# A macaron block on eight cores: gate, up, weighting, high and low parts as separate steps in a new order, stack rows dealt out, warm-ups moved

## The chip, the cores and the metric

One Trainium2 chip, all eight cores, one launch. Each core works alone: it gets the whole input and all weights and writes one eighth of the output. The metric is the device time in microseconds of the slowest core. The kernel before takes 152.54 us, the median of three runs (152.07 to 154.27).

## What is computed

The input is x of 1024 tokens by 256. Three residual steps follow each other, each behind a layer norm without parameters:

```python
x = x + 0.5 * ffn(layernorm(x))
x = x + attention(layernorm(x))
x = x + 0.5 * ffn(layernorm(x))

def ffn(x):                                # 8 experts of width 96, top 2
    scores = einsum('bsd,ed->bse', x, w_gate_router)
    topk_scores, topk_idx = top_k(scores, 2)
    weights = sum(softmax(topk_scores)[..., None] * one_hot(topk_idx, E), axis=-2)
    gate = einsum('bsd,efd->bsef', x, w_gate_proj)
    up = einsum('bsd,efd->bsef', x, w_up_proj)
    return einsum('bsef,edf,bse->bsd', silu(gate) * up, w_down_proj, weights)

def holo_linear(x, basis, phase, amp):     # q, k, v and output projection; 64 harmonics
    return einsum('bsh,oh->bso', einsum('bsd,hd->bsh', x, basis), amp * cos(phase))
```

Attention has 16 heads of 16, every query against all 1024 keys, without a mask. The arithmetic is fp32 in and out. The same FFN weights serve the first and the last step.

## The kernel before, in words

**Tiling.** Core c gets the eight tiles of 128 tokens turned round so that its own tile is the first. It computes the first FFN for all eight tiles, since it needs keys and values of all of them; queries, the rest of attention and the last FFN only for its own tile. The eight tiles go in two blocks of four, 512 tokens each. Layer norms are numbered 0 and 1 (before the first FFN, one per block), 2 and 3 (before attention), 4 (before the last FFN).

**Products.** An fp32 product is made of three products of parts: each operand is cut into a high part (fp32r) and a low part (what is left), and high by high, high by low and low by high are added up in one bank (`product`, L873). So every operand takes two more operations: a cast to the high part, on ACT, and a subtraction for the low part, on DVE for what TensorE made (L712) and on POOL for weights (L462).

**The FFN** computes all experts densely, 768 hidden columns in six chunks of 128 (`CH`). A chunk q of a block of tokens goes through: the gate, 6 matmuls of 512 columns on PE; the up, 6 more; silu of the gate on ACT (L568); multiplication with the up product on DVE (L761); weighting with the routing weights on POOL (`weigh`, L442); its high part on ACT (`hid_hi`, L496) and its low part on DVE (`hid_lo`, L696); then the down products on PE (L981, `DOWN, block, tile, part`). Chunks 0 to 5 are of block 0, 6 to 11 of block 1. Routing is `ROUTE` (product on PE L923, copy on ACT), `TOP` (the top two, DVE L663 to L690, with transposes on PE L947) and `SPREAD` (the weights spread over the hidden columns: DVE L751, PE L892, ACT L561).

**Attention.** The residuals with the bases (`RES_Q`, `RES_KV`; parts L721 on DVE) are multiplied by amp·cos(phase) (`SINE`, `ANGLE`, `HOLO` prepare these weights on DVE and ACT) to queries, keys and values (L1020, L1012, L1031). Queries and keys are cut into three bfloat16 parts each, and SyncE's DMA queue stacks them as six groups of 16 rows: K_PARTS = (0, 0, 0, 1, 1, 2) and Q_PARTS = (0, 1, 2, 0, 1, 0), so that one product over 96 rows (`ks`, which lies in the memory of `big`, and `qs`) holds the six products of parts (L392 for keys, L399 for queries). Per head and block of keys, an item of 32: a maximum product (`MAX`, PE L1062, reduced on DVE, L791), a score product turned round with two more rows for the maximum (`SCORES`, L1084, exponential on ACT, L591), and the product with the values (`PV`, L1102). Items 0 to 15 are of block 0. `MERGE` reconciles the maxima of the two blocks; its exponential stands on ACT.

**The last FFN** is `GU2` (gate and up of the own tile, L1123), then GATE2, UP2 and HID2 on ACT, DVE and POOL, `HT` (transposes) and `DOWN2` (L1143).

**Order.** No scheduler moves anything. A list of stages is written by hand (L63 to L105), and the program of each of the five engines walks the same list and issues its own share of each stage, so one entry sets the place of that stage on every engine it uses. In the kernel before, `GU` is gate and up on PE together with the silu on ACT and the multiplication on DVE, and `HID` is weighting, high and low part together:

```python
elif st[0] == "HID":          # on POOL; hid_hi on ACT, hid_lo on DVE
    weigh(st[1])
```

The part of the list up to layer norm 3 is written out, the part for the items of attention comes from a loop in which the maxima run two groups of four heads ahead of the scores. `WARM, n, bank` issues n matmuls of the identity with itself on PE whose result nobody reads (L902); the kernel before has 30 of them at the start, some around layer norm 3, and 2 between layer norm 4 and its transposes. SyncE's queue isn't in the list: it first issues the loads of x and of the weights, then the stacks in a fixed order.

Of the kernel before, what the change touches and what calls it, by code (L numbers as in the profile page):

```python
# [36 lines left out]
def macaron_block(nc, x_in, w_gate, w_up, w_down, w_router, basis, basis_out, phase, amp, out):  # L37
# [25 lines left out]
    stages = [("STATS", 0, 0), ("STATS", 0, 1), ("STATS", 0, 2), ("LN", 0), ("SPLIT", "router", 0), ("WARM", 30, 7),  # L63
              ("SPLIT", "gate", 0), ("SPLIT", "up", 0), ("XN", 0), ("STATS", 1, 0), ("STATS", 1, 1), ("STATS", 1, 2),
              ("XT", 0), ("LN", 1), ("SPLIT", "gate", 1), ("ANGLE",), ("SPLIT", "up", 1),
              ("GU", 0, 0), ("SPLIT", "down", 0), ("SPLIT", "down", 1), ("SPLIT", "gate", 2), ("ROUTE", 0),
              ("GU", 0, 1), ("SPLIT", "up", 2), ("XN", 1), ("SPLIT", "basis", 0), ("TOP", 0), ("GU", 0, 2),
              ("XT", 1), ("SPLIT", "down", 2), ("SINE",), ("HOLO",), ("GU", 0, 3), ("SPREAD", 0), ("GU", 0, 4),
              ("HID", 0), ("ROUTE", 1), ("GU", 0, 5), ("HID", 1), ("HID", 2), ("HID", 3), ("GU", 1, 0), ("HID", 4),
              ("HID", 5), ("SPLIT", "holo", 0), ("DOWN", 0, 0, 0), ("DOWN", 0, 1, 0), ("TOP", 1),  # L70
              ("SPLIT", "basis", 1), ("SPLIT", "holo", 1), ("DOWN", 0, 0, 1), ("GU", 1, 1), ("STATS", 2, 0),
              ("DOWN", 0, 1, 1), ("SPREAD", 1), ("DOWN", 0, 2, 0), ("DOWN", 0, 2, 1), ("STATS", 2, 1),
              ("DOWN", 0, 3, 0), ("STATS", 2, 2), ("HID", 6), ("DOWN", 0, 3, 1), ("HID", 7), ("LN", 2), ("GU", 1, 2),
              ("XN", 2), ("GU", 1, 3), ("XT", 2), ("HID", 8), ("RES_Q",), ("GU", 1, 4), ("RES_KV", 0), ("QUERY",), ("HID", 9),
              ("QUERY_REST",), ("KEY", 0, 0), ("KEY", 0, 1), ("KEY_REST", 0, 0), ("GU", 1, 5),
              ("HID", 10), ("KEY_REST", 0, 1), ("HID", 11), ("SPLIT", "basis_o", 0), ("DOWN", 1, 0, 0),
              ("DOWN", 1, 1, 0), ("DOWN", 1, 0, 1), ("ONES",), ("STATS", 3, 0), ("DOWN", 1, 1, 1),
              ("DOWN", 1, 2, 0), ("STATS", 3, 1), ("DOWN", 1, 2, 1), ("STATS", 3, 2), ("WARM", 1, 2),
              ("DOWN", 1, 3, 0), ("DOWN", 1, 3, 1), ("LN", 3), ("WARM", 1, 2), ("WARM", 3, 2), ("MAX", 0),
              ("MAX", 1), ("VALUE", 0), ("MAX", 2), ("MAX", 3), ("VALUE", 1), ("WARM", 1, 2), ("XN", 3),  # L80
              ("PARTS", 0), ("MAX", 4), ("TURN_MAX", 0), ("MAX", 5), ("XT", 3), ("WARM", 2, 2), ("MAX", 6),
              ("MAX", 7), ("PARTS", 1), ("RES_KV", 1)]

    LEAD = 2
    between = {(0, 1): [("KEY", 1, 0), ("KEY", 1, 1), ("KEY_REST", 1, 0), ("KEY_REST", 1, 1)],
               (0, 2): [("VALUE", 2)], (0, 3): [("OUT_W",)], (1, 1): [("VALUE", 3)], (6, 0): [("MERGE",)]}
    for g in range(GROUPS):
        for j in range(GH):  # L90
            stages += [("SCORES", GH * g + j)]
            stages += [("MAX", GH * (g + LEAD) + j)] if g + LEAD < GROUPS else []
            stages += [("PV", g - 1, j)] if g >= 1 else []
            stages += [("TURN_MAX", g + 1)] if j == 1 and g + 1 < GROUPS else []
            stages += [("TURN_PV", g - 2)] if j == 2 and g >= 2 else []
            stages += between.get((g, j), [])
# [1086 lines left out]
```

## Time and profile before

| what | value |
|---|---|
| median of 3 runs | 152.54 us |
| the profiled execution | 152.46 us |
| its span, slowest core (core 2) | 150.7 us |
| spans of the eight cores | 149.8, 150.0, 150.7, 147.8, 147.0, 150.4, 149.5, 148.7 us |
| mean granted clock of TensorE, per core | 0.966, 0.964, 0.966, 0.977, 0.988, 0.966, 0.964, 0.977 |
| PE busy, matmuls | 130.1 us, 86% of the span |
| PE busy, weight loads (beside the matmuls) | 100.3 us, 67% |
| DVE busy | 100.6 us, 67% |
| ACT busy | 74.9 us, 50% |
| POOL busy | 47.2 us, 31% |
| DMA | 8.70 MB, mean 58 GB/s |

How to read it: the span runs from the first to the last instruction of the slowest core, and the execution's own time is 1.8 us more. Busy times are sums over the whole span and say nothing of when an engine waits. The granted clock is the share of full speed that TensorE was allowed; 1.00 is the 2.4 GHz level and 0.50 the 1.2 GHz level, and a value between them means that a stretch holds some of each. In a timeline row, the bracket gives the idle time just before the instruction and who ended it.

### The profile page before, as it was taken

The numbers are of one execution on the slowest core, as the hardware profiler recorded it, in microseconds if no ns is written. First come the engines' busy times: TensorE is split into PE (matmuls) and PEld (weight loads), VectorE is DVE, ScalarE is ACT, GpSimd is POOL, SyncE is SP. The second block draws the span as 40 slices with busy tenths as digits, with TensorE's granted clock in tenths as the row PEclk, the third lists the DMA queues.
The fourth block names the chain that finished last, engine by engine and source line by source line (L and its number), as shares of the span: only waits on it lengthen the run. The fifth ranks groups of instructions, "written<-read, shape, count | busy, mean of one in ns | idle before, by whom it ended". The sixth has DMA issues, their size and how long they took to land.

```text
span 150.7 us, 2761 instructions; the slowest of 8 cores (147.0 to 150.7 us)
## 1 busy us (share of the span) xinstructions
PE 130.1 (86%) x1018; PEld 100.3 (67%) x1018; DVE 100.6 (67%) x257; ACT 74.9 (50%) x145; POOL 47.2 (31%) x56
## 2 busy tenths in 40 slices
PE   5982999799989889978697987799799998986993
PEld 5982667577869788866597965455355555555982
DVE  0133897989498768762887298989578886145662
ACT  4005574554761133444846028588678888721230
POOL 4027199847962751630446020000000000001120
PEclk9997589999999999999999999999999999999599
DMA  3899900000500000000038994029990000000001
GB/s 82 54 264 374 322 38 4 0 2 0 139 0 4 0 2 2 9 0 0 4 90 148 123 119 55 0 61 133 123 106 1 4 0 4 0 0 0 4 0 37
DMA packets 7029, 8.70 MB, mean 58 GB/s; under 512 B 936, under 2 KB 5224, under 8 KB 7016
## 3 DMA queue, kind: packets, MB, share of 16 engines
q1 hardware_dynamic: 7016, 8.53, 31.1%
q8 instruction: 8, 0.13, 0.4%
q14 instruction: 5, 0.04, 0.1%
HBM read 4.27 MB, written 0.13 MB: 29 GB/s over the span
## 4 chain that ended last, share of the span: by engine, by line
PE 58%; DVE 15%; DMA 10%; ACT 7%; issue 4%; SPq 2%; POOL 2%; DVEq 0%; ACTq 0%
PE bank L873 21%; PE bank L981 8%; DMA many<-w_up_in 6%; PE bank L892 5%; PE bank L1102 5%; PE bank L1123 4%; PE bank L1084 4%; DMA big<-k_cut 4%; PE bank L1062 3%; DVE big L696 3%; DVE xn L653 2%; PE bank L1143 2%; ACT many L591 1%; DVE neg_max L791 1%; PE bank L1012 1%
## 5 line engine op out<-in xcount | busy, mean ns | idle before, releaser
L456 POOL TENSOR_TENSOR rstd<-var_eps,minus_half 128x4 f32<-128x4 f32 (+1 forms) x5 | 4.7, 946 | 67.1 <-DVE var_eps L638 47.5
L791 DVE TENSOR_REDUCE neg_max<-bank 128x1 f32<-128x512 f32 x32 | 21.2, 687 | 4.5 <-PE bank L1062 4.5
L591 ACT ACTIVATE many<-bank 128x512 f32<-128x512 f32 x32 | 18.9, 598 | 4.0 <-PE bank L1084 3.5
L981 PE MATMUL bank<-down_hi,big 128*128 128x256 f32 x96 | 19.0, 286 | 1.3 <-DVE big L696 1.3
L442 POOL TENSOR_TENSOR feat<-feat,route_w 128x512 f32<-128x512 f32 x12 | 17.3, 1458 | 7.6 <-ACT route_w L561 3.8
L981 PEld LDWEIGHTS bank<-down_hi,big 128*128 128x128 f32 x96 | 15.4, 188 | 2.1 <-DVE big L696 1.9
L902 PE MATMUL bank<-ident 128*128 128x128 f32 x80 | 12.3, 317 | 1.5 <-POOL minus_half L427 1.5
L1062 PE MATMUL bank<-big,qs 96*128 96x512 bf16 x32 | 11.9, 382 | 1.9 <-DVE neg_max L791 1.0
L1102 PE MATMUL bank<-many,v_mem 128*32 128x128 f32 x256 | 13.2, 284 | 0.3 <-ACT many L591 0.3
L568 ACT ACTIVATE feat<-bank 128x512 f32<-128x512 f32 x12 | 7.2, 596 | 12.8 <-PE bank L873 11.5
L981 PE MATMUL bank<-down_lo,big 128*128 128x256 f32 x48 | 13.4, 279 | 0.0
L624 DVE BATCH_NORM_STATS2 stats<-x 128x6 f32<-128x256 f32 x16 | 6.3, 419 | 10.6 <-DMA x<-x_in 10.5
L1084 PE MATMUL bank<-qs,big 98*128 98x128 bf16 x128 | 12.6, 221 | 0.5 <-ACT many L591 0.5
L761 DVE TENSOR_TENSOR feat<-feat,bank 128x512 f32<-128x512 f32 x12 | 8.1, 682 | 7.1 <-PE bank L873 7.1
L902 PEld LDWEIGHTS bank<-ident 128*128 128x128 f32 x80 | 11.7, 231 | 1.5 <-POOL minus_half L427 1.5
L1084 PEld LDWEIGHTS bank<-qs,big 98*128 98x128 bf16 x128 | 8.0, 100 | 5.1 <-issue 3.1
L892 PE MATMUL bank<-ident,xn 128*128 128x128 f32 x36 | 6.5, 315 | 5.4 <-ACT xn L520 3.3
L696 DVE TENSOR_TENSOR big<-feat,big 128x512 fp32r<-128x512 f32 x12 | 10.6, 905 | 0.1
L1102 PEld LDWEIGHTS bank<-many,v_mem 128*32 128x32 f32 x256 | 5.2, 108 | 6.9 <-issue 5.0
L496 ACT CAST big<-feat 128x512 fp32r<-128x512 f32 x12 | 7.3, 619 | 4.6 <-POOL feat L442 4.4
L892 PEld LDWEIGHTS bank<-ident,xn 128*128 128x128 f32 x36 | 4.7, 159 | 7.3 <-issue 3.7
L981 PEld LDWEIGHTS bank<-down_lo,big 128*128 128x128 f32 x48 | 9.0, 188 | 0.1
(186 smaller groups left out, 283.2 us busy)
## 6 DMA issues: line engine op xcount, KB each, us to landing
big<-k_cut SPq DMA_DIRECT2D x24, 128.0 KB
many<-w_gate_in SPq DMA_DIRECT2D x3, 256.0 KB, 8.4
many<-w_up_in SPq DMA_DIRECT2D x3, 256.0 KB, 8.7
many<-w_down_in SPq DMA_DIRECT2D x1, 768.0 KB, 10.0
x<-x_in SPq DMA_DIRECT2D x2, 256.0 KB, 5.7
x<-x_in SPq DMA_DIRECT2D x1, 512.0 KB, 11.0
many<-v_mem SPq DMA_DIRECT2D x4, 128.0 KB, 2.4
qs<-q_cut SPq DMA_DIRECT2D x6, 64.0 KB, 2.4
```

The source lines that it names most:

```text
L442: pool.tensor_tensor(feat[:, n % NH, :], feat[:, n % NH, :], route_w[:, g % 2, :], ALU.mult).then_inc(weighed_s, 1)
L591: act.activation(probs[:, n % PROBS, :], scores_b[n % 2], ACT.Exp, scale=SCALE).then_inc(scores_read, 1)
L696: dve.tensor_tensor(hid[:, g % 2, 1, m, :], feat[:, n % NH, :], hid[:, g % 2, 0, m, :].bitcast(F32), ALU.subtract).then_inc(hid_lo_s, 1)
L761: dve.tensor_tensor(feat[:, n % NH, :], feat[:, n % NH, :], ffn_banks(m)[1], ALU.mult).then_inc(gated_s, 1)
L791: dve.tensor_reduce(neg_max[:, n // GH, n % GH, :], max_b[n % 2], AX_X, ALU.max, negate=True).then_inc(max_read, 1)
L873: ins = pe.matmul(dst, stationary[a](dh), moving[b](dh), start=(c == 0), stop=(c == len(order) - 1))
L892: ins = pe.transpose(dst[0:width if width < 32 else P, c * rows:(c + 1) * rows], src, ident[0:rows, 0:rows])
L902: pe.matmul(banks8[st[2]][:, 0:P], ident[:, :], ident[:, :], start=True, stop=True)
L981: ins = pe.matmul(down_b[tile % 2][:, 0:D], hid[:, g, a, m, i * P:(i + 1) * P], (down_hi, down_lo)[b][:, m, :], start=(m == 0 and k == 0), ...
L1062: pe.matmul(max_b[i % 2], qs[0:PART_ROWS, h // HALF, h % HALF, :], ks[b][0:PART_ROWS, h, :], start=True, stop=True).then_inc(max_full, 1)
L1084: ins = pe.matmul(scores_b[i % 2][:, kt * P:(kt + 1) * P], ks[b][:, h, kt * P:(kt + 1) * P], qs[:, h // HALF, h % HALF, :], start=True, st ...
L1102: ins = pe.matmul(pv_b[g % 2][32 * j:32 * j + 32, 0:P], v1[:, b * BT + kt, hg * GH + j, :], probs[:, (GH * g + j) % PROBS, kt * P:(kt + 1) ...
```

## The change

The list of stages is written anew from head to tail, as one list without a loop, and its entries are finer:

- `GU` becomes `G` (gate on PE, silu on ACT) and `U` (up on PE, multiplication on DVE); `HID` becomes `WEIGH` (POOL), `HI` (ACT) and `LO` (DVE). Each can now stand at a place of its own.
- The order is new. In the head, the normalisation of block 0 stands ahead of the cuts of gate and up; in the first block several gates and ups run ahead of the routing weights. Gate and up of chunk 4 of block 1 stand between the transposes of layer norm 2 and `RES_Q`; the key products of block 0 stand between gate 5 and up 5 and behind up 5. `VALUE` 0 goes ahead of the first maxima, `SCORES` 0 ahead of `RES_KV` 1, and in the loop of attention single maxima, scores and value products change places. `MERGE` moves from the first score of group 6 to behind score 27.
- The warm-up of 30 matmuls at the start becomes 15 at the start and 18 (`WARM_X`) that wait for the first block of x to be loaded. At the tail 1, 5 and 3 warm-ups stand where 2 stood; one more stands before the first key product.
- `GU2_HI` takes the four matmuls of the gate with the high part of x out of the first `GU2` and gives them a stage of their own; their order on PE is the same.
- The rows of the stacks are dealt out: part c of head row d lies in row c + 6 d instead of 16 c + d, for keys and for queries alike. Number and size of the loads are unchanged.

```diff
-    stages = [("STATS", 0, 0), ("STATS", 0, 1), ("STATS", 0, 2), ("LN", 0), ("SPLIT", "router", 0), ("WARM", 30, 7),
-              ("SPLIT", "gate", 0), ("SPLIT", "up", 0), ("XN", 0), ("STATS", 1, 0), ("STATS", 1, 1), ("STATS", 1, 2),
...
+    stages = [("SPLIT", "router", 0), ("STATS", 0, 0), ("STATS", 0, 1), ("WARM", 15, 7), ("STATS", 0, 2), ("LN", 0),
+              ("XN", 0), ("WARM_X", 18, 7), ("SPLIT", "gate", 0), ("STATS", 1, 0), ("SPLIT", "up", 0),
...
-                            sp.dma_start(ks[b][c * HD:(c + 1) * HD, heads, :].rearrange("p h t -> p (h t)"),
+                            sp.dma_start(ks[b][c:PART_ROWS:SLOTS, heads, :].rearrange("p h t -> p (h t)"),
...
-                    sp.dma_start(qs_in[c * HD:(c + 1) * HD, :, :],
+                    sp.dma_start(qs_in[c:PART_ROWS:SLOTS, :, :],
...
-                elif st[0] == "HID":
+                elif st[0] == "WEIGH":
                     weigh(st[1])
...
-                elif kind == "GU":
+                elif kind == "G":
                     _, g, m = st
                     n = g * CH + m
                     act.wait_ge(gate_full, n + 1)
...
-                elif kind == "HID":
+                elif kind == "HI":
                     hid_hi(st[1])
...
-                if kind == "WARM":
-
+                if kind in ("WARM", "WARM_X"):
+
+                    if kind == "WARM_X":
+                        pe.wait_ge(x_in_s[0], 16)
                     for _ in range(st[1]):
                         pe.matmul(banks8[st[2]][:, 0:P], ident[:, :], ident[:, :], start=True, stop=True)
...
+                elif kind == "U":
+                    _, g, m = st
+                    q = g * CH + m
                     if g == 0:
                         lo_ready(pe, "up", m // 2)
...
+                elif kind == "GU2_HI":
+
+                    pe.wait_ge(max_read, ITEMS)
+                    pe.wait_ge(scores_read, ITEMS)
+                    pe.wait_ge(hi_s, h_no[("XT", 4, 0)] + 1)
```

On ACT, at the start of the program, the cuts (CAST) of the router, of gate and of up stood ahead of the normalisation of x (xn). Before:

```order
L508 CAST router<-router_in 128x2x8
L508 CAST gate_hi<-many 128x512
L508 CAST up_hi<-many 128x512
L520 ACTIVATE xn<-x,shift_x,rstd 128x256 x2
L514 CAST xt_hi<-bank 128x512 x2
```

After:

```order
L512 CAST router<-router_in 128x2x8
L524 ACTIVATE xn<-x,shift_x,rstd 128x256 x2
L512 CAST gate_hi<-many 128x512
L512 CAST up_hi<-many 128x512
L518 CAST xt_hi<-bank 128x512 x2
```

The two normalisations moved past two casts; the high part of the transposed x (xt_hi) stays behind both.

On PE, behind the queries of the own tile (res_q with holo), stood both key products (res_k with holo), and then gate and up of the last chunk. Before:

```order
L1020 MATMUL bank<-res_q,holo_lo 128x128
L1012 MATMUL bank<-res_k,holo_hi 128x512
L1012 MATMUL bank<-res_k,holo_lo 128x512
L1012 MATMUL bank<-res_k,holo_hi 128x512
L1012 MATMUL bank<-res_k,holo_lo 128x512
L873 MATMUL bank<-xt_hi,gate_hi 128x512 x2
L873 MATMUL bank<-xt_hi,gate_lo 128x512 x2
L873 MATMUL bank<-xt_lo,gate_hi 128x512 x2
L873 MATMUL bank<-xt_hi,up_hi 128x512 x2
L873 MATMUL bank<-xt_hi,up_lo 128x512 x2
L873 MATMUL bank<-xt_lo,up_hi 128x512 x2
L981 MATMUL bank<-down_hi,big 128x256
```

After, with one warm-up (ident alone):

```order
L1029 MATMUL bank<-res_q,holo_lo 128x128
L877 MATMUL bank<-xt_hi,gate_hi 128x512 x2
L877 MATMUL bank<-xt_hi,gate_lo 128x512 x2
L877 MATMUL bank<-xt_lo,gate_hi 128x512 x2
L908 MATMUL bank<-ident 128x128
L1021 MATMUL bank<-res_k,holo_hi 128x512
L1021 MATMUL bank<-res_k,holo_lo 128x512
L877 MATMUL bank<-xt_hi,up_hi 128x512 x2
L877 MATMUL bank<-xt_hi,up_lo 128x512 x2
L877 MATMUL bank<-xt_lo,up_hi 128x512 x2
L1021 MATMUL bank<-res_k,holo_hi 128x512
L1021 MATMUL bank<-res_k,holo_lo 128x512
```

The gate moved ahead of the key products, and the second key product moved behind the up.

On PE at the tail, between the output projection (out_w) and the gate of the last FFN, stood two warm-ups and the transposes of layer norm 4 (ident with xn), then the routing. Before:

```order
L1047 MATMUL bank<-out_w_hi,xt_lo 128x256
L902 MATMUL bank<-ident 128x128 x2
L892 MATMUL bank<-ident,xn 128x128 x2
L937 MATMUL bank<-router,xt_hi 128x8 x4
L937 MATMUL bank<-router,xt_lo 128x8 x2
L1123 MATMUL bank<-gate_hi,xt_hi 128x256 x2
L1123 MATMUL bank<-gate_lo,xt_hi 128x256 x2
L1123 MATMUL bank<-gate_hi,xt_lo 128x256 x2
```

After:

```order
L1056 MATMUL bank<-out_w_hi,xt_lo 128x256
L908 MATMUL bank<-ident 128x128 x5
L896 MATMUL bank<-ident,xn 128x128 x2
L908 MATMUL bank<-ident 128x128 x3
L943 MATMUL bank<-router,xt_hi 128x8 x4
L943 MATMUL bank<-router,xt_lo 128x8 x2
L1125 MATMUL bank<-gate_hi,xt_hi 128x256 x2
L1125 MATMUL bank<-gate_lo,xt_hi 128x256 x2
L1139 MATMUL bank<-gate_hi,xt_lo 128x256 x2
```

Warm-ups went in on both sides of the transposes (the single one stands a little earlier), and the four matmuls of the gate with xt_hi come from the new stage, in the same place.

## Rows read from the trace of the kernel before

**Rows 1.** Span and mean granted clock, two of the eight cores.

```profile
core 2: 150.7 us, clock 0.966
...
core 4: 147.0 us, clock 0.988
```

**Rows 2.** Timeline, core 2: PE after waits (start, length, what, [idle before, releaser]).

```profile
53.16 0.66 PE L892 MATMUL bank<-ident,spread 128*128 128x128 f32 x4 [0.85 <-DVE spread L751]
...
65.45 0.41 PE L873 MATMUL bank<-xt_hi,basis_hi 128*128 128x128 f32 x2 [1.01 <-DVE xt_lo L712]
...
72.70 0.47 PE L1012 MATMUL bank<-res_k,holo_hi 128*128 128x512 f32 x1 [1.80 <-DVE res_v L721]
...
80.60 0.39 PE L981 MATMUL bank<-down_hi,big 128*128 128x256 f32 x1 [0.81 <-DVE big L696]
...
108.51 0.39 PE L1062 MATMUL bank<-big,qs 96*128 96x512 bf16 x1 [0.92 <-DMA big<-k_cut]
...
127.89 0.38 PE L1084 MATMUL bank<-qs,big 98*128 98x128 bf16 x4 [0.48 <-ACT many L591]
```

**Rows 3.** Timeline, core 2, head: layer norm, weight parts, first gate.

```profile
11.48 0.16 DVE L649 SCALAR_TENSOR_TENSOR shift_x<-mean_var,rstd 128x2 f32<-128x2 f32 x1 [1.16 <-POOL rstd L456]
...
12.37 0.62 ACT L508 CAST up_hi<-many 128x512 fp32r<-128x512 f32 x1 [0.50 <-DMA many<-w_up_in]
12.44 1.27 POOL L462 TENSOR_TENSOR gate_lo<-many,gate_hi 128x512 fp32r<-128x512 f32 x1 [0.81 <-DVE xn L653]
12.90 1.09 ACT L520 ACTIVATE xn<-x,shift_x,rstd 128x256 f32<-128x256 f32 x2
...
15.98 1.55 PE L873 MATMUL bank<-xt_hi,gate_hi 128*128 128x512 f32 x2
```

**Rows 4.** Windows of core 2: busy us (x count) of PE, PEld, DVE, ACT, POOL; granted clock; DMA share; GB/s.

```profile
18.00:19.00 1.00, 1.00 (x3) 0.75 (x3) 0.93 (x6) 0.00 (x0) 0.56 (x1) 0.50 0.87 329
20.00:60.00 40.00, 37.78 (x211) 31.02 (x210) 32.54 (x83) 18.48 (x34) 27.17 (x21) 1.00 0.06 15
138.00:144.00 6.00, 6.00 (x38) 6.00 (x39) 3.52 (x17) 1.13 (x3) 0.93 (x2) 0.72 0.01 3
```

**Rows 5.** Timeline, core 2: DVE in the first block.

```profile
24.86 0.69 DVE L761 TENSOR_TENSOR feat<-feat,bank 128x512 f32<-128x512 f32 x1 [0.97 <-PE bank L873]
...
25.60 2.77 DVE L653 TENSOR_SCALAR xn<-x,mean_var,rstd 128x256 f32<-128x256 f32 x2
...
40.48 0.69 DVE L761 TENSOR_TENSOR feat<-feat,bank 128x512 f32<-128x512 f32 x1 [2.11 <-PE bank L873]
...
48.00 0.39 DVE L663 MAX8 top<-bank 128x8 f32<-128x8 f32 x4 [0.56 <-PE bank L947]
```

**Rows 6.** The chain that ended last, core 2 (start, us, what).

```profile
73.87 2.76 PE bank L873 x12
...
138.79 5.92 PE bank L1123 x36
```

**Rows 7.** The same chain on core 4.

```profile
70.18 4.36 PE bank L873 x12
...
136.62 4.42 PE bank L1123 x36
```

**Rows 8.** Stack loads: SyncE's issues of block 1, one us of it, one of the weight loads.

```profile
99.28 8.21 SPq L392 DMA_DIRECT2D big<-k_cut  x12
109.00:110.00 1.00, 1.00 (x22) 0.52 (x15) 0.79 (x2) 0.38 (x1) 0.00 (x0) 1.00 1.14 126
12.00:13.00 1.00, 0.00 (x0) 0.00 (x0) 0.29 (x1) 0.63 (x2) 0.56 (x1) 1.00 1.02 393
```

**Rows 9.** Groups by line, DVE: busy us, mean ns.

```profile
L696 DVE TENSOR_TENSOR big<-feat,big 128x512 fp32r<-128x512 f32 x12 | 10.6, 905 | 0.1
...
L777 DVE SCALAR_TENSOR_TENSOR v_mem<-v_mem 128x512 f32<-128x512 f32 x1 | 1.7, 1665 | 0.0
...
L775 DVE SCALAR_TENSOR_TENSOR v_mem<-v_mem 128x512 f32<-128x512 f32 x1 | 0.7, 693 | 0.0
```

More of the change, by code:

```diff
@@ L52, in macaron_block @@
     ITEMS = BLOCKS * HEADS
-    PART_ROWS = len(K_PARTS) * HD
+    SLOTS = len(K_PARTS)
+    PART_ROWS = SLOTS * HD
     ROWS = PART_ROWS + 2
@@ L60, in macaron_block @@
     assert (TILES, D, HARM, BW, SUB, PART_ROWS) == (8, 256, 64, 512, 16, 96)
-    stages = [("STATS", 0, 0), ("STATS", 0, 1), ("STATS", 0, 2), ("LN", 0), ("SPLIT", "router", 0), ("WARM", 30, 7),
-              ("SPLIT", "gate", 0), ("SPLIT", "up", 0), ("XN", 0), ("STATS", 1, 0), ("STATS", 1, 1), ("STATS", 1, 2),
[L65 to L82, printed above, removed]
@@ L86, in macaron_block @@
[L86 to L96, printed above, removed]
-        stages += [("PARTS", g + LEAD)] if g + LEAD < GROUPS else []
-        stages += [("PV_OUT", g - 1)] if g >= 1 else []
-        stages += between.get((g, GH), [])
@@ L755, in _ @@
                         route(g, t_no[("ROUTE", 2, 0)], 1)
-                elif kind == "GU":
+                elif kind == "U":
                     _, g, m = st
@@ L762, in _ @@
                                       ALU.mult).then_inc(gated_s, 1)
-                elif kind == "HID":
+                elif kind == "LO":
                     hid_lo(st[1])
@@ L952, in _ @@
                     turned(n, [spread[:, i, :, :].rearrange("p e r -> p (e r)") for i in range(BT)])
-                elif kind == "GU":
+                elif kind == "G":
                     _, g, m = st
@@ L961, in _ @@
                             xt(block_of(g)), *(turned_parts(("XT", g)) if m == 0 else ())).then_inc(gate_full, 1)
+                elif kind == "U":
+                    _, g, m = st
+                    q = g * CH + m
                     if g == 0:
@@ L1109, in _ @@
                     turned(n, [pv_t[:, st[1] % HG, :]])
+                elif kind == "GU2_HI":
+                    pe.wait_ge(max_read, ITEMS)
+                    pe.wait_ge(scores_read, ITEMS)
+                    pe.wait_ge(hi_s, h_no[("XT", 4, 0)] + 1)
+                    for c, (weights, dh) in enumerate((w, dh) for w in (gate_hi, gate_lo) for dh in range(DH)):
+                        pe.matmul(seen_as(gate2_b[0], hid2[0]), xt_hi[:, dh, BW:BW + P], weights[:, PARTS2[0], dh, :],
+                                  start=(c == 0), stop=False)
                 elif kind == "GU2":
@@ L1118, in _ @@
                         freed(pe, t_no[("ROUTE", 2, 0)])
-                    if hf == 0:
-                        pe.wait_ge(max_read, ITEMS)
-                        pe.wait_ge(scores_read, ITEMS)
                     for c, ((a, b), dh) in enumerate((ab, dh) for ab in THREE for dh in range(DH)):
+                        if st == ("GU2", 0, 0) and not a:
+                            continue
                         ins = pe.matmul(seen_as(dst, hid2[hf]), own[a](dh), parts[b][:, PARTS2[hf], dh, :],
```

39 lines of the change are left out of this document (38 added, 1 removed), and 12 rows, old and new, of tables (between, stages).

## The prediction, made before the changed kernel ran

> **What bounds the kernel now.** I read the cores first: the time is that of the slowest, core 2 with 150.7 us, while core 4 does the same work in 147.0 us at a higher mean clock [rows 1]. The page of the profile then gives TensorE (PE) 86% of the span, VectorE (DVE) 67%, ScalarE (ACT) 50%. So PE's order is the spine, and only two things can shorten it: the stretches in which PE waits, and those in which it runs at half clock. The timeline has the waits as the bracket of the instruction behind them: 0.85, 1.01, 1.80, 0.81, 0.92 and 0.48 us [rows 2]. Each has another releaser, so this is no one resource but an order in which work that could fill the hole stands behind it. The reader is to see in the windows that core 2 runs at a granted clock of 0.50 at 18 us and 0.72 in its tail [rows 4], and what that costs by putting equal work of two cores side by side: 36 matmuls of the last FFN take 5.92 us on core 2 and 4.42 on core 4, and the 12 matmuls of the last gate-and-up of block 1 take 2.76 on core 2 and 4.36 on core 4 [rows 6, 7]. Core 4's drop follows its own copy of the 1.80 us wait. So a drop costs 1.5 to 1.6 us, it comes behind waits, and which core it hits differs.
>
> The last view is DVE's timeline: it works 32.5 of the 40 us from 20 to 60 [rows 4], and of its few waits there three are for PE (0.97, 2.11, 0.56) [rows 5]. In the first block PE and DVE wait for each other in turn.
>
> **Head.** ACT now normalises its half of x before it cuts gate and up. In the run before, the shift was ready at 11.48 + 0.16, but ACT began the two normalisations at 12.90 behind two casts [rows 3]; now at about 11.7, 1.2 us sooner. The first gate needs the cut of x and the low part of gate. Its high part is then cast at 12.8 to 13.4, the low part on GpSimd (POOL) takes 1.27 [rows 3], so it is ready near 14.7; ACT's casts of the transposed x end about then too. Gate starts at 14.7 instead of 15.98: 1.25 us. The warm-up is cut in two, 15 matmuls at the start and 18 behind the arrival of x, so PE is busy until shortly before the transposes; I take it that the clock stays up, and with it the 0.97 us that DVE waited for a late up product goes. DVE's normalisation of block 1, begun at 25.60 and lasting 2.77, then ends 1.25 + 0.97 = 2.2 us sooner. From there DVE has work in hand, because gates and ups of block 0 are done ahead of the routing: the 2.11 us wait at 40.48 goes as well, so the second routing starts 2.2 + 2.1 = 4.3 us before its 48.00 [rows 5]. PE by itself would be 5.2 us ahead there (it also loses its 0.85 us wait at 53.16 [rows 2]), but it has to wait for the routing's spread, so DVE sets the lead: **4.3 us**. Bounds: 5.2 us if DVE keeps up, 0 if the product of routing and waiting is unchanged. A core like 4, whose head was never slow, has only the 2.1.
>
> **Middle.** Behind the transposes of layer norm 2 now stand gate and up of chunk 4, and only then the first residual product, so the 1.01 us wait is covered by 2.76 us of matmuls: **1.0 us**. The 1.80 us wait for the key residual is filled with the gate of chunk 5, half of 2.76, that is 1.4, and one warm-up matmul. DVE has more in front of that residual than before, so I keep 0.6 us of wait: **1.2 us**. What would be late next is the weighting of chunk 11: up 5 ends, then DVE multiplies, POOL weights, ACT and DVE cut, and the down products need the result. That gave the 0.81 us wait; one key product (0.47) now stands between, so **0.3 us**. If POOL and DVE were late instead the wait would come back whole, 0 us. The steps of layer norm 3 (the first maxima, four reduces ahead of the normalisation on DVE) keep their order, and the added warm-ups there lie in waits: 0. Scores 0 goes ahead of the residual of block 1 and gives ACT an exponential early; the key chain still sets the next product, so 0, with 1.0 us as the upper end.
>
> **Stack rows dealt out.** Row c*16+d becomes row c+6d; both operands of each score product move together, so the product is the same, and the number of DMAs and bytes is unchanged. What can change is the rate. The stack loads move 126 GB/s at a DMA share of 1.14, while the weight loads, spread over all 128 partitions, move 393 GB/s at 1.02 [rows 8]: the engines are equally busy, a third of the bytes pass, so something at the target holds them. Maximum 16 waits 0.92 us for that load [rows 2]. SyncE issues 12 loads of 128 KB in 8.21 us [rows 8], that is 190 GB/s at most, so anything above that makes the issue the limit and the first half lands some 3 us sooner. Bounds 0 (rate unchanged) and 0.92; the nearest row is the weight loads, which are spread as the new rows are: **0.9 us**.
> The Trainium skill (SBUF — State Buffer, "Door 1: The DMA port swizzle") says that the partition number picks one of 16 ports, four neighbours sharing one. By it 16 neighbouring rows lie on 4 ports and 16 rows six apart on 13, the fullest with 2 rows instead of 4; the sum would be the same 0.9.
>
> **End of attention and tail.** The merge of the two blocks stood between ACT's exponentials and held them; it moves behind score 27, so the 0.48 us wait goes: **0.5 us**. In the tail, warm-ups of 1, 5 and 3 matmuls stand where 2 stood, filling the waits around the last layer norm. I take it that the clock is kept: 5.92 - 4.42 = 1.5 us on core 2. The gate's high half is separated without a change of order. On DVE the last up weighting now goes ahead of the last gate step; both need the last two products, which I charge 0.2: **1.3 us**. Bounds -0.2 and 1.5.
>
> **The sum.** 4.3 + 1.0 + 1.2 + 0.3 + 0.9 + 0.5 + 1.3 = 9.5 us, so core 2's span goes from 150.7 to 141.2. Core 4 has 2.1 + 1.0 + 1.2 + 0.3 + 0.9 + 0.5 - 0.2 = 5.8, and its own drop of 4.36 - 2.76 = 1.6 behind a wait that is mostly filled: 147.0 - 7.4 = 139.6, so core 2's kind remains the slowest. The profiled execution took 152.46 us, 1.8 beyond that span, and lies 0.1 under the median of 152.54: 143.0. With eight cores, each with some waits left, I expect one that still meets a drop of 1.5; at a likelihood of 0.8 this adds 1.2: **144.2 us**, own range 141.5 to 146.5.
>
> **Rivals.**
> *DVE keeps the pace.* It had only 7.5 us to spare from 20 to 60 us [rows 4], and the head's 4.3 us uses more than half. If moved work only moves its waits, what stays is 1.2 of ACT's order, 0.9 for the stacks, 0.5 and 1.3: 152.5 - 3.9 = 148.6 us. For it: every wait of PE before 60 us is ended by DVE. Against: three of DVE's waits are ended by PE.
> *The warm-up does not hold.* PE may idle between the first 15 matmuls and the arrival of x, and go into the second batch cold. Then the head gives back about 1.6 and the tail 1.5: 144.2 + 3.1 = 147.3 us. For it: core 4's drop came behind a wait of only 1.8 us [rows 2, 7]. Against: core 4, with a full head, never dropped there.
> *Slower: DVE and POOL lock each other.* The same kind of step took 0.69 us (L775) and 1.67 (L777) beside POOL work [rows 9]; the low parts of the hidden (12, mean 905 ns, so a quarter of them long) are of that kind too. A denser schedule lays more of them beside POOL's weighting. If 12 steps more (nine low parts and three of the key cuts and sine) go from short to long, the price is 12 x 0.98 = 11.8 us against 9.5 gained: 152.5 + 2.3 = 154.8 us; it decides from the tenth step on.
> The Trainium skill (SBUF — State Buffer, "Who interferes with whom") says that a DVE instruction with two SBUF inputs and a GpSimd instruction that reads SBUF exclude each other for a whole instruction. It speaks against this change; L777 beside L775 agrees with it, and the time by it is this rival's.
> *Dealing changes nothing* moves the forecast by 0.9 only, to 145.1, inside its range.
>
> **How the numbers follow.** Forecast 0.52, DVE keeps the pace 0.22, warm-up does not hold 0.16, slower 0.10. The range has to reach the first two rivals: 141.0 to 149.8. A measurement of this kernel tells about 2% from no change, so faster means under 149.5: all of the forecast, most of the first two rivals, 0.78; within 2% 0.14; slower 0.08.
>
> **What would show it.** In the new profile: the first gate near 14.7 us on a core like 2, with a granted clock of 1.00 there; no wait of PE above 0.6 us before the residual and key products; the second routing on DVE near 43.7; stack loads above 180 GB/s and no wait for them at maximum 16; 36 tail matmuls in 4.4 us. I am wrong if PE's waits before 60 us still add up to over 2.5 us behind DVE, if the mean of the hidden's low parts rises well above 0.9 us, or if half the cores still show a clock under 0.9 in the tail.

## The result, and the profile after

The changed kernel takes 143.15 us, the median of its four runs, against 152.31 beside it; the ratio is 0.941 (95% interval 0.936 to 0.946). One of the four took 148.78 us, in a slower state that shows now and then in either kernel, with a lower clock on two cores; ratios, intervals and counts of cores are from runs outside it. The profiled execution took 142.51 us with a span of 140.7, so again 1.8 us lie outside the span. The slowest core is now core 5. Its cores, three of eight:

```profile
core 1: 138.0 us, clock 1.000
core 2: 140.2 us, clock 0.988
...
core 5: 140.7 us, clock 0.988
```

Against [rows 1] the mean clock is higher, and a new pattern shows: a core has either 1.000 or 0.988. The steps at which the forecast put its terms, in the timeline of PE on core 5 (the bracket is the idle time ahead and who ended it):

```profile
14.36 0.76 PE L877 MATMUL bank<-xt_hi,gate_hi 128*128 128x512 f32 x2 [0.70 <-POOL gate_lo L466]
...
36.11 0.47 PE L877 MATMUL bank<-xt_hi,up_hi 128*128 128x512 f32 x1 [2.27 <-DVE feat L765]
...
64.60 0.34 PE L877 MATMUL bank<-xt_hi,basis_hi 128*128 128x128 f32 x2
...
69.04 0.47 PE L1021 MATMUL bank<-res_k,holo_hi 128*128 128x512 f32 x1
...
75.10 0.39 PE L990 MATMUL bank<-down_hi,big 128*128 128x256 f32 x1 [0.21 <-DVE big L700]
...
101.08 0.38 PE L1071 MATMUL bank<-big,qs 96*128 96x512 bf16 x1
```

Read against [rows 2]: the waits of 1.01 us before the residuals and 1.80 before the keys are gone, the 0.81 before the down products is 0.21, and maximum 16 (the row at 101.08) no longer waits for its load. But the first block has a new wait of 2.27 us before up 5. The windows of core 5 (busy us of PE, PEld, DVE, ACT, POOL; granted clock, DMA share, GB/s):

```profile
18.00:19.00 1.00, 1.00 (x6) 0.84 (x5) 0.97 (x2) 0.00 (x0) 1.00 (x2) 1.00 0.25 94
20.00:60.00 40.00, 37.73 (x207) 31.13 (x206) 32.67 (x87) 18.84 (x36) 25.71 (x20) 0.96 0.06 15
37.00:38.00 1.00, 1.00 (x5) 0.53 (x4) 0.64 (x2) 0.87 (x2) 1.00 (x1) 0.64 0.85 205
97.00:98.00 1.00, 1.00 (x17) 0.59 (x16) 0.86 (x3) 1.00 (x3) 0.00 (x0) 1.00 0.78 223
128.00:134.00 6.00, 5.79 (x49) 5.56 (x48) 3.81 (x18) 1.96 (x6) 1.10 (x2) 1.00 0.00 0
```

The half clock of the head is gone here (1.00 at 18 us), and so is that of the tail. It has come back in the middle of the first block: the window at 37 us is on its way from 1.00 to the 0.50 level, right behind the new wait. Of the eight cores 2, 4, 5 and 7 have such a stretch between 37 and 46 us. Core 0, to which x came soonest, has it still in the head, from 14 to 18 us, behind a wait that the kernel before does not have on any core (core 0):

```profile
14.22 1.38 PE L877 MATMUL bank<-xt_lo,gate_hi 128*128 128x512 f32 x2 [1.03 <-DVE xt_lo L716]
```
The stack loads of core 5 move 223 GB/s at a share of 0.78, against 126 at 1.14 in [rows 8].

Five stretches, cut at instructions that both kernels have, add up to the whole. For core 2 before and core 5 after, in us:

| stretch | before | after | gained |
|---|---|---|---|
| start to first gate | 15.98 | 14.36 | 1.62, of it 0.87 because x came sooner |
| first gate to first residual product, without gate and up 4 (2.74) where they stand before it | 49.47 | 47.50 | 1.97 |
| from there to the last down product, without the same | 18.28 | 16.35 | 1.93 |
| last down product to last value product | 46.26 | 43.19 | 3.07 |
| last value product to last down product of the tail | 15.32 | 13.95 | 1.37 |
| sum | | | 9.96 |

The span fell by 10.0. When x comes differs from core to core in both kernels. The second half of block 0's x was there at 8.95 us on core 2 before, at 8.08 on core 5 and 7.53 on core 2 after.

### The profile page after: what moved, and what is told of

It reads as the page before. It is cut to its first block, busy times and chain, and to the rows that moved or that the text cites. A ratio compares the mean times of both kernels' runs of the same rounds, so it can differ in the third digit from the quotient of the medians.

```text
span 140.7 us, 2800 instructions; the slowest of 8 cores (138.0 to 140.7 us)
## 1 busy us (share of the span) xinstructions
PE 128.7 (91%) x1038; PEld 100.2 (71%) x1038; DVE 98.5 (70%) x257; ACT 73.5 (52%) x145; POOL 47.3 (34%) x56
## 4 chain that ended last, share of the span: by engine, by line
PE 62%; DVE 15%; DMA 7%; ACT 5%; issue 5%; POOL 2%; SPq 2%; POOLq 1%; DVEq 0%
PE bank L877 19%; PE bank L990 10%; DMA x<-x_in 7%; PE bank L1111 7%; PE bank L1093 6%; PE bank L1071 5%; PE bank L896 3%; DVE feat L765 2%; PE bank L929 2%; PE bank L1159 2%; DVE xt_lo L716 2%; ACT many L595 1%; PE bank L908 1%; ACT qs L588 1%; PE bank L1139 1%
## 5 line engine op out<-in xcount | busy, mean ns | idle before, releaser
L446 POOL TENSOR_TENSOR feat<-feat,route_w 128x512 f32<-128x512 f32 x12 | 17.8, 1498 | 10.3 <-DVE feat L765 5.8
L595 ACT ACTIVATE many<-bank 128x512 f32<-128x512 f32 x32 | 18.4, 598 | 3.3 <-PE bank L1093 1.6
L990 PE MATMUL bank<-down_hi,big 128*128 128x256 f32 x96 | 18.5, 284 | 0.2 <-DVE big L700 0.2
L908 PE MATMUL bank<-ident 128*128 128x128 f32 x100 | 15.4, 310 | 2.1 <-POOL minus_half L431 1.5
L908 PEld LDWEIGHTS bank<-ident 128*128 128x128 f32 x100 | 14.6, 225 | 2.4 <-POOL minus_half L431 1.5
L700 DVE TENSOR_TENSOR big<-feat,big 128x512 fp32r<-128x512 f32 x12 | 11.5, 976 | 1.1 <-ACT big L500 1.0
L877 PE MATMUL bank<-xt_hi,up_hi 128*128 128x512 f32 x24 | 7.6, 399 | 2.3 <-DVE feat L765 2.3
L716 DVE TENSOR_TENSOR xt_lo<-bank,xt_hi 128x512 fp32r<-128x512 f32 (+2 forms) x11 | 6.2, 589 | 4.0 <-ACT xt_hi L518 4.0
L877 PE MATMUL bank<-xt_hi,gate_hi 128*128 128x512 f32 x24 | 8.4, 432 | 0.7 <-POOL gate_lo L466 0.7
```

The lines of the kernel that those rows point to most:

```text
L446: pool.tensor_tensor(feat[:, n % NH, :], feat[:, n % NH, :], route_w[:, g % 2, :], ALU.mult).then_inc(weighed_s, 1)
L595: act.activation(probs[:, n % PROBS, :], scores_b[n % 2], ACT.Exp, scale=SCALE).then_inc(scores_read, 1)
L700: dve.tensor_tensor(hid[:, g % 2, 1, m, :], feat[:, n % NH, :], hid[:, g % 2, 0, m, :].bitcast(F32), ALU.subtract).then_inc(hid_lo_s, 1)
L716: dve.tensor_tensor(lo, seen_as(t_b[n], hi), hi.bitcast(F32), ALU.subtract).then_inc(t_free[t_bank[n]], 1)
L877: ins = pe.matmul(dst, stationary[a](dh), moving[b](dh), start=(c == 0), stop=(c == len(order) - 1))
L908: pe.matmul(banks8[st[2]][:, 0:P], ident[:, :], ident[:, :], start=True, stop=True)
```

## Experiments

Each ran beside the kernel before on the same chip; the ratio is to that. The changed kernel's own is 0.941 [0.936, 0.946]. No run takes back the order of the first block, or ACT's new order, by itself.

### Rows dealt out: alone, taken back, and dealt in another way

```diff
 # before_dealt: in the kernel before
-    ks[b][c * HD:(c + 1) * HD, heads, :]
+    ks[b][c:PART_ROWS:SLOTS, heads, :]
 # after_contiguous: in the changed kernel, the other way round
 # after_stride2: in the changed kernel
-    ks[b][c:PART_ROWS:SLOTS, heads, :]
+    ks[b][c // 2 * 32 + c % 2:c // 2 * 32 + 32:2, heads, :]
 # each time the same for the queries
```

> The kernel before with only the stack rows dealt out. Theory A (the rows that a load writes set its rate): the loads of block 1 go from 125 GB/s to about 200, end at about 108 us instead of 112.5, the 0.92 us wait of maximum 16 goes, and the time is 151.4 us against 152.3. Theory B (the rate has another cause): still 125 GB/s and 152.3 us.

> The changed kernel with the stack rows one behind the other again. Theory A: 125 GB/s again; the loads start at 94.6 us and their first half lands 8.1 us later, at 102.7, where maximum 16 is wanted at 100.6 to 101.1, so a wait of 1.6 to 2.1 us and 145.0 us against 143.15: dealing is worth more in the new order than the 0.9 of the forecast. Theory A2 (worth 0.9 as in the forecast): 144.1. Theory B: 143.2.

> The changed kernel with another dealing: part c of head row d in row 32*(c//2) + c%2 + 2d, so that the 16 rows of a load lie in 8 groups of four neighbours instead of 4 (contiguous) or 13 of 16 (changed). Theory A (how many groups of four rows a load writes sets its rate; 8 are enough to leave the issue as the limit): stack loads near 200 GB/s and 143.2 us. Theory B (rate in proportion to the spread in between): about 160 GB/s, the first half of block 1 lands near 100.5, no wait or one under 0.5 us, 143.5 us. Theory C (only loads over the whole 96 rows are fast): 125 GB/s and 149.8 us as with contiguous rows.

Measured: before_dealt 152.06 us, ratio 1.006 [0.998, 1.014]; after_contiguous 149.78 us, 0.986 [0.973, 1.000]; after_stride2 142.87 us, 0.935 [0.924, 0.947]. The same two lines are worth nothing in one order of stages and 6.6 us in the other. The rate is the simple part. Windows of the stack loads, first with dealt rows in the old order (core 4), then contiguous in the new order (core 1, with what follows), then with stride 2 (core 4):

```profile
102.00:104.00 2.00, 1.98 (x27) 0.93 (x27) 1.91 (x5) 1.69 (x4) 0.00 (x0) 1.00 0.74 202
136.00:142.00 6.00, 5.95 (x28) 5.98 (x29) 2.86 (x16) 1.25 (x3) 0.00 (x0) 0.50 0.01 3
```

```profile
98.00:100.00 2.00, 2.00 (x30) 1.47 (x27) 1.98 (x4) 1.75 (x4) 0.00 (x0) 1.00 1.12 127
102.00:104.00 2.00, 1.20 (x10) 0.40 (x10) 0.73 (x2) 0.47 (x2) 0.00 (x0) 0.78 1.13 127
104.00:106.00 2.00, 2.00 (x18) 1.12 (x17) 0.69 (x1) 0.63 (x2) 0.00 (x0) 0.50 1.11 135
108.00:110.00 2.00, 2.00 (x13) 1.47 (x14) 1.48 (x6) 1.45 (x3) 0.00 (x0) 0.50 0.00 0
```

```profile
97.00:99.00 2.00, 2.00 (x35) 1.12 (x31) 1.83 (x5) 1.98 (x5) 0.00 (x0) 1.00 0.75 204
```

Contiguous rows give 127 GB/s, either dealing 202 to 204. The Trainium skill (SBUF — State Buffer, "Door 1: The DMA port swizzle (why `[64,N]` ≈ `[32,N]`)") says that four neighbouring partitions share one of 16 ports. By it a load reaches 4 ports contiguous, 8 with stride 2 and 13 or 14 with stride 6. The runs agree that the first is slow, and show that the other two are alike here. The share of 0.75 says that the DMA engines are then no longer full. SyncE spends 7.7 us on issuing the 12 loads of block 1 with stride 2 and 8.7 in the changed kernel, that is 204 and 181 GB/s; that its issue is then the limit fits this, and no run tests it.

What the rate is worth is decided elsewhere. In the old order dealing took the 0.92 us wait away, and attention fell from 46.3 to 45.2 us. But the second window of before_dealt shows what became of it: 6 us of the tail at a clock of 0.50, where core 2 before had 0.72 [rows 4]; the tail took 16.9 us on six of the eight cores, instead of 15.3 on core 2 before. In the new order maximum 16 is wanted some 6.5 us sooner, the slow load isn't there, and PE waits:

```profile
82.21 0.60 PE L1071 MATMUL bank<-big,qs 96*128 96x512 bf16 x2 [1.23 <-DMA big<-k_cut]
...
102.80 0.39 PE L1071 MATMUL bank<-big,qs 96*128 96x512 bf16 x1 [1.31 <-DMA big<-k_cut]
```

Two waits of 1.2 and 1.3 us would make 2.5. The rest is the clock: core 1 ran at 0.50 from 103 to 116 us, and each of the eight cores had such a stretch of 6 to 13 us behind the second wait. Theory A had the place of that wait right and the price too low by nearly five us, since it left out the clock behind it and the first wait, for the loads of block 0, which all eight cores had too.

### The warm-ups

```diff
 # after_head30: in the changed kernel
-    ("WARM", 15, 7), ("STATS", 0, 2), ("LN", 0), ("XN", 0), ("WARM_X", 18, 7),
+    ("WARM", 30, 7), ("STATS", 0, 2), ("LN", 0), ("XN", 0),
 # after_tail2: in the changed kernel
-    ("WARM", 1, 4), ("Y",), ("XN", 4), ("WARM", 5, 4), ("XT", 4), ("TOP", 2), ("WARM", 3, 4),
+    ("Y",), ("XN", 4), ("WARM", 2, 4), ("XT", 4), ("TOP", 2),
 # before_warm: all of the change's warm-ups of head and tail in the kernel before
 # before_dealt_warm: these and the dealt rows in the kernel before
```

> The changed kernel with the 30 warm-ups at the start, as before, and none behind the arrival of x. Theory A (the two-part warm-up keeps the clock): cores that get x late idle for 3 us and run the first gate and up at a granted clock of 0.50; some 1.5 us longer, 144.7 us. Theory B (DVE sets the pace of the first block, and the drop of the clock comes later anyhow): the head shows the half clock, but the drop at 37 to 47 us is gone on these cores, and the time is 143.2 us.

> The changed kernel with two warm-ups between layer norm 4 and its transposes, as before, in place of 1, 5 and 3. Theory A (the warm-ups keep the clock of the tail): most cores fall to half clock from about 131 us, the 36 matmuls take 5.9 us instead of 4.0, and the time is 144.7 us. Theory B (the tail keeps its clock because attention ahead of it waits less): 143.2 us with a clock of 1.00 there.

> The kernel before with only the warm-ups of the change: 15 at the start and 18 behind the arrival of x, and 1, 5 and 3 around the last layer norm. Theory A (the forecast's terms for the clock; the head run gave nothing, the tail run 1.5): 150.8 us, 36 tail matmuls in 4.1 us at a clock of 1.00 on most cores. Theory B (warm-ups only move a drop to another place): 152.3 us.

> The kernel before with both the rows dealt out and the warm-ups. Alone the first gave a ratio of 1.006 and the second 0.995. Theory A (each alone takes a wait or a drop away and another drop of the clock eats it; with both nothing is left to eat it): 152.3 - 0.9 - 1.5 = 149.9 us, ratio 0.984, no half clock behind 100 us on any core. Theory B (neither is worth anything in this order of stages): ratio 0.995 to 1.0, 151.5 to 152.3 us.

Measured: after_head30 143.38 us, ratio 0.950 [0.937, 0.963]; after_tail2 144.83 us, 0.955 [0.940, 0.970]; before_warm 152.00 us, 0.995 [0.989, 1.000]; before_dealt_warm 151.10 us, 0.987 [0.982, 0.993].

Taking the head's second batch out of the changed kernel cost nothing that these runs can show: the two intervals overlap. The clock of the head was kept there by the rest of the new head, above all ACT's order, which makes the wait ahead of the first transposes shorter. This wait before (core 2) and in after_head30 (core 1, where x came half a microsecond sooner):

```profile
14.13 0.66 PE L892 MATMUL bank<-ident,xn 128*128 128x128 f32 x2 [3.33 <-ACT xn L520]
```

```profile
12.44 1.07 PE L896 MATMUL bank<-ident,xn 128*128 128x128 f32 x8 [1.62 <-ACT xn L524]
```

From the statistics of the second half of x to these transposes it took 5.2 us before and 4.0 here, and the clock stayed at 1.00 behind the wait, as it did on core 4 behind one of 2.34 us. So theory A of that run fell. But the batch does hold the clock where ACT keeps its old order. In before_warm x came to core 2 as late as before (statistics of the second half at 8.94 and 8.95 us), and the same places read:

```profile
13.77 1.07 PE L892 MATMUL bank<-ident,xn 128*128 128x128 f32 x8 [0.52 <-ACT xn L520]
```

```profile
18.00:19.00 1.00, 1.00 (x6) 0.52 (x5) 0.96 (x2) 0.00 (x0) 1.00 (x2) 1.00 0.74 279
```

No core of before_warm had half clock in the head, against cores 1, 2, 5 and 7 of the kernel before. Either the new order of the head or the batch does it alone, and with both there each looks worthless when it is taken back. What neither does is shown by core 0 of the changed kernel, and by core 3 of after_head30: behind waits of 1.03 and 1.55 us for xt_lo these fell all the same.

In the tail the warm-ups do what the forecast said, but not on every core. With the old two, cores 1 and 5 of after_tail2 fell to half clock, core 0 did not:

```profile
129.00:136.00 7.00, 6.82 (x32) 6.85 (x33) 3.29 (x17) 1.27 (x4) 0.46 (x1) 0.52 0.00 0
```

```profile
126.00:133.00 7.00, 6.85 (x53) 6.33 (x54) 5.00 (x22) 2.35 (x6) 1.43 (x2) 1.00 0.00 0
```

Its spans were 143.5 and 142.0 on these two and 137.4 to 141.0 on the others: with eight cores the slowest one has it. The time agrees with theory A's 144.7 us, but the interval reaches down to that of the changed kernel, so it is the trace that shows the effect.

In the kernel before, the same warm-ups cleared the tail on all eight cores, and the time stayed. Other falls had taken the place. Seven of the eight cores now fell between 69 and 76 us, behind the wait of 1.8 us for the key residual, where three did before. On the eighth and slowest, core 2, it was the wait for the slow load and a fall behind it (timeline, then windows behind the wait and of the tail):

```profile
108.24 0.39 PE L1064 MATMUL bank<-big,qs 96*128 96x512 bf16 x1 [1.38 <-DMA big<-k_cut]
```

```profile
109.00:112.00 3.00, 3.00 (x30) 1.52 (x30) 1.51 (x3) 1.77 (x3) 0.00 (x0) 0.56 1.02 112
138.00:144.00 6.00, 5.83 (x49) 5.79 (x50) 3.66 (x18) 2.17 (x6) 1.58 (x3) 1.00 0.00 0
```

With both parts the ratio is 0.987, near theory A's 0.984: none and 0.5% alone, 1.3% together.

### The middle in the old order

```diff
 # after_old_middle: in the changed kernel
-    ("XT", 2), ("HI", 9), ("G", 1, 4), ("U", 1, 4), ("LO", 8), ("WEIGH", 9), ("RES_Q",), ("WEIGH", 10),
-    ("RES_KV", 0), ("QUERY",), ("G", 1, 5), ("LO", 9), ("QUERY_REST",), ("WARM", 1, 2), ("KEY", 0, 0),
-    ("U", 1, 5), ("KEY_REST", 0, 0), ("KEY", 0, 1), ("WEIGH", 11),
+    ("XT", 2), ("HI", 9), ("RES_Q",), ("G", 1, 4), ("U", 1, 4), ("LO", 8), ("WEIGH", 9), ("WEIGH", 10),
+    ("RES_KV", 0), ("QUERY",), ("LO", 9), ("QUERY_REST",), ("KEY", 0, 0), ("KEY", 0, 1),
+    ("KEY_REST", 0, 0), ("G", 1, 5), ("U", 1, 5), ("WEIGH", 11),
```

> The changed kernel with the middle in the order of before: RES_Q ahead of gate and up of chunk 4, both key products ahead of gate and up of chunk 5, without the warm-up. Theory A (the forecast's terms of 1.0 and 1.2): waits of 1.0 and 1.8 us on PE return, 145.3 us. Theory B (the waits return and bring a drop of the clock at 68 to 73 us on most cores, 1.5 to 1.9 us more): 147.0 us. Theory C (DVE is ahead in the new order, so the waits stay away): 143.2 us.

Measured: 148.01 us, ratio 0.974 [0.964, 0.983], so 3.3% or 5.0 us behind the changed kernel's 0.941. PE on core 0, and its clock behind the first wait:

```profile
63.33 0.41 PE L877 MATMUL bank<-xt_hi,basis_hi 128*128 128x128 f32 x2 [1.88 <-DVE xt_lo L716]
...
72.19 0.47 PE L1021 MATMUL bank<-res_k,holo_hi 128*128 128x512 f32 x1 [1.81 <-DVE res_v L725]
...
80.06 0.39 PE L990 MATMUL bank<-down_hi,big 128*128 128x256 f32 x1 [0.81 <-DVE big L700]
```

```profile
64.00:68.00 4.00, 4.00 (x13) 3.15 (x13) 0.29 (x1) 0.86 (x2) 0.00 (x0) 0.57 0.00 0
```

The three waits make 4.5 us against 0.33 in the changed kernel (0.12 and 0.21), and four cores also fell to half clock between 60 and 68 us. So the middle is the largest of the parts of the order that were taken back. Theory B's sum was too low by one us, theory A's by 2.7. The first wait is 1.88, not 1.01: PE arrives earlier, and DVE not.

### Attention in the old order

```diff
 # after_old_attention: in the changed kernel, from scores 0 to the last value product
-    ("SCORES", 0), ("RES_KV", 1), ("SCORES", 1), ... one list ..., ("PV", 7, 3),
+    ("RES_KV", 1)] + the loop of the kernel before, MERGE at (6, 0)
```

> The changed kernel with the attention part of the list in the order of before (scores 0 behind RES_KV 1, the loop, MERGE at the first score of group 6), rows dealt out and everything ahead of and behind it as changed. Theory A (the forecast): the order of attention is worth the 0.48 us wait of the merge, 143.6 us. Theory B (from the dealt-only run, where attention took 45.2 us from the last down product to the last value product, against 43.2 in the changed kernel): worth 2.0, 145.1 us.

Measured: 145.11 us, ratio 0.950 [0.940, 0.960]: 1.4 us by the ratios and 2.0 by the medians. The intervals overlap, so the times alone don't decide; the trace does, for theory B. PE on core 6:

```profile
90.67 0.47 PE L1019 MATMUL bank<-res_k,holo_hi 128*128 128x512 f32 x1 [0.99 <-DVE res_v L723]
...
121.85 0.33 PE L1091 MATMUL bank<-qs,big 98*128 98x128 bf16 x3 [0.48 <-ACT many L593]
```

The 0.48 us wait of the forecast is back, and the key product of block 1 waits 0.99 us instead of 0.64. The seven cores that kept their clock in attention took 45.0 us for it against 43.2. These two waits make 0.8 of the 1.8, and all waits of PE in this stretch 1.2 (core 1: 3.6 us in all against 2.4); where the rest lies the runs don't show. Core 6, the slowest, fell to half clock behind the 0.99 us wait, from 93 to 99 us, and took 47.3.

### The new wait of the first block

```diff
 # after_holo_later
-    ("HOLO",), ("U", 0, 3), ("LO", 0),
+    ("U", 0, 3), ("HOLO",), ("LO", 0),
 # after_fill
-    ("U", 0, 4), ("U", 0, 5), ...  ("LO", 4), ("DOWN", 0, 0, 0),
+    ("U", 0, 4), ("WARM", 6, 4), ("U", 0, 5), ...  ("LO", 4), ("WARM", 3, 5), ("DOWN", 0, 0, 0),
 # after_fill_holo: both, with WARM 1 and WARM 6
```

> The changed kernel with one entry moved: the weights amp times cos(phase) (HOLO, three operations of DVE, 2.8 us beside nothing and 4.5 us beside POOL's weighting) go behind the multiplication of up 3 instead of ahead of it. Theory A (DVE's order makes PE's one long wait of the first block, 2.3 us before up 5, and the half clock that follows it on most cores): the wait falls under 0.8 us, the half clock between 34 and 47 us goes, and the time is 140.9 us. Theory B (DVE's sum of work in the first block sets the pace): the wait only moves to the first down product, 143.2 us.

> The changed kernel with warm-ups in the two places where PE waits in the first block: 6 between up 4 and up 5, 3 ahead of the first down product. Theory A (the half clock at 34 to 47 us on most cores comes behind these waits, and a busy PE is spared it): no core under a clock of 0.90 between 20 and 60 us, which gives back the 1.9 us that tell core 2 from core 1 (first gate to first residual product 50.8 and 48.9 us): 141.3 us. Theory B (warm-ups only move the drop, or hold up the products behind them): half clock elsewhere, 143.2 to 144.0 us.

> Both edits together: HOLO behind the multiplication of up 3, and warm-ups in the waits that this order leaves (1 ahead of up 5, 6 ahead of the first down product). HOLO alone shortened the way from first gate to first residual product by 0.3 us on cores that kept their clock and lengthened it by 3 on those that didn't. Theory A (the warm-ups keep the clock everywhere, the order's 0.3 to 0.5 us is left): 141.8 us, below the 142.3 of the filled kernel. Theory B (the wait inside the first down stage, 1.06 us, can't be filled from outside, and the clock falls behind it): half clock at 41 to 48 us on some cores, 144 to 145 us.

Measured: after_holo_later 145.10 us, ratio 0.951 [0.944, 0.958]; after_fill 142.27 us, 0.935 [0.927, 0.942]; after_fill_holo 142.24 us, 0.932 [0.924, 0.939].

Moving HOLO took the 2.27 us wait and put others behind it (core 4):

```profile
37.97 0.72 PE L877 MATMUL bank<-xt_hi,up_hi 128*128 128x512 f32 x2 [0.23 <-DVE feat L765]
...
40.33 0.39 PE L990 MATMUL bank<-down_hi,big 128*128 128x256 f32 x1 [0.37 <-DVE big L700]
...
42.02 0.38 PE L990 MATMUL bank<-down_hi,big 128*128 128x256 f32 x1 [1.06 <-DVE big L700]
```

So DVE's sum of work sets the pace there (theory B). That the kernel got slower goes with the half clock behind the moved wait, which lasted some 6 us instead of 3.4 on four cores (core 4, all of this window):

```profile
43.00:49.00 6.00, 6.00 (x30) 5.84 (x29) 4.62 (x25) 0.00 (x0) 1.73 (x2) 0.51 0.01 3
```

The warm-ups do the reverse: the waits are as long for DVE, but PE is busy in them, and the clock stays. PE's windows of the first block in the filled kernel (core 5), for comparison with the 0.96 above:

```profile
20.00:60.00 40.00, 38.84 (x229) 32.97 (x228) 33.46 (x87) 18.86 (x36) 26.70 (x21) 1.00 0.06 15
```

In the profiled execution all eight cores have a mean clock of 1.000. Over the runs compared, 15 of 24 core spans of the changed kernel (three runs) had a clock of 0.99 or less, 3 of 32 of the filled one (four runs). It is 0.9 us faster by the medians and 0.6% by the ratios, whose intervals overlap, so that it is faster is not shown. Theory A's clock came, and less than its 1.9 us. The last kernel is no different from it; two of its cores still fell between 43 and 48 us, where theory B had put it.

## Why the prediction was right, step by step

The forecast of 144.2 us stands beside 143.15, and its 9.5 us of span beside 10.0. The sum was better than its terms: the head was put 2.6 us too high and the rest 2.2 too low, and 0.9 us more came from x arriving sooner on the slowest core. That the two sums lie so near is luck.

**Head and first block: 4.3 us predicted, about 1.7 measured; this step failed.** The order on ACT gave its part: first gate to arrival of x fell by 0.75 us (1.25 forecast; PE still waits 0.70 for POOL's gate_lo). The clock of the head stayed up on cores that get x late; either the head's new order or the warm-ups would have done it. What failed is "from there DVE has work in hand". The second routing on core 2 did start at 43.7 us, as forecast, but partly because x came 1.4 us sooner there; on core 5, where it came 0.9 us sooner, it started at 45.7:

```profile
43.71 0.38 DVE L667 MAX8 top<-bank 128x8 f32<-128x8 f32 x4
```

```profile
45.72 0.38 DVE L667 MAX8 top<-bank 128x8 f32<-128x8 f32 x4
```

From first gate to first residual product core 5 gained 1.97 us, of which 1.01 is the wait covered by the next term. The rival "DVE keeps the pace" held in this block: PE was busy for 37.73 of 40 us, before 37.78 [rows 4], and the whole gap is one wait for DVE. DVE's own waits for PE did shrink, from 3.6 us in [rows 5] to 1.25 (0.46 and 0.79) between 24 us and the second routing. But on five cores, core 5 among them, DVE lost 1.7 us of that again to HOLO, which now runs beside POOL (the rows stand below). Behind the wait the half clock costs core 5 about 1.4 us: first gate to first residual product took 50.2 us, and 48.7 to 49.0 on cores 1, 3 and 6, which have the same wait and never fell. Core 2, with three waits and a fall, took 50.8. The test named in the prediction, waits before 60 us of over 2.5 us behind DVE, is met by cores 0 (3.26 in all), 2 (0.92, 0.61 and 1.03) and 4 (2.54), and just missed by core 5 (2.27).

**Residual, key and down waits: 1.0 + 1.2 + 0.3 = 2.5 predicted, 1.01 + 1.93 = 2.9 measured.** I had kept 0.6 us of the key wait; 0.12 is left. Taken back from the changed kernel the same entries cost 5.0 us, since waits grow when PE arrives earlier, and the clock falls behind them.

**Stack rows 0.9 and merge 0.5, together 1.4 predicted, 3.1 measured.** In the old order dealing took 1.1 us out of attention, as forecast. The order of attention, which I valued by the one wait of the merge, is worth 1.4 to 2.0. And the sentence that without dealing the forecast would move by 0.9 only was wrong by nearly five us: 149.8, not 145.1. The stack loads also passed the bound of 190 GB/s that the forecast took from SyncE's issue: windows of them show 202 to 223.

**Tail: 1.3 predicted, 1.37 measured**, by the mechanism named. The first and the last of the 36 matmuls on core 5:

```profile
130.05 0.48 PE L1125 MATMUL bank<-gate_hi,xt_hi 128*128 128x256 f32 x2
...
134.20 0.41 PE L1139 MATMUL bank<-up_hi,xt_lo 128*128 128x256 f32 x2
```

They take 4.6 us, against 5.92 [rows 6].

**The allowance of 1.2 us** for a core that still meets a drop was the right kind of thing: the slowest core of the profiled execution is one with a drop, of 1.4. But I had counted it beside 4.3 us of the first block that included none.

**The rival of DVE and POOL locking each other** named a mechanism that is there, at a smaller price. The low parts of the hidden rose from a mean of 905 ns [rows 9] to 976:

```profile
L700 DVE TENSOR_TENSOR big<-feat,big 128x512 fp32r<-128x512 f32 x12 | 11.5, 976 | 1.1 <-ACT big L500 1.0
```

That is 0.9 us, not 11.8. HOLO adds 1.7 us, and is the cleanest sight of the mechanism. In the kernel before its first two operations took this long on each of the eight cores (core 2):

```profile
33.72 0.68 DVE L785 TENSOR_TENSOR v_mem<-v_mem 128x512 f32<-128x512 f32 x1
34.43 0.43 DVE L786 TENSOR_SCALAR v_mem<-v_mem 128x512 f32<-128x512 f32 x1
```

In the changed kernel POOL was idle on core 2 from 30.6 to 31.6 us, and on core 5 it was at work:

```profile
30.58 0.68 DVE L789 TENSOR_TENSOR v_mem<-v_mem 128x512 f32<-128x512 f32 x1
31.30 0.43 DVE L790 TENSOR_SCALAR v_mem<-v_mem 128x512 f32<-128x512 f32 x1
```

```profile
30.82 1.43 DVE L789 TENSOR_TENSOR v_mem<-v_mem 128x512 f32<-128x512 f32 x1
32.28 1.40 DVE L790 TENSOR_SCALAR v_mem<-v_mem 128x512 f32<-128x512 f32 x1
```

1.72 us more for the same two operations, and cores 0, 1, 3 and 6 are like core 5. Core 5 has one wait of 2.27 us where core 2 has 0.92, 0.61 and 1.03, in sum no less, so this decides where PE waits rather than how long: on core 2 DVE meets POOL later, and three low parts of the hidden take 4.97 us there, 3.58 on core 5. The Trainium skill (SBUF — State Buffer, "Who interferes with whom") names both kinds, two inputs in SBUF and the two-port mode of an operation with one; the rows agree.

## What to carry to other kernels

A wait of TensorE has two prices, its own length and the half clock that may follow it. Taking one wait away gained nothing here while another fall of the clock could take its place, so the parts of such a change are to be tried together and taken back one by one; that they are worth little alone doesn't say that they are worth little. When a stage moves earlier, ask anew of every load behind it whether it is there in time: slow stack rows cost nothing in the old order and 6.6 us in the new one. On eight cores, value a thing that strikes some cores by its effect on the slowest.
